# Query preparation by groups of 256 rows, with later groups inside the first attention tiles

## What was changed

A group is two tiles, 256 rows. The rounding before the fp8 product is ordered by single groups. Roots of the third norm, norms, turns and products go by groups; VectorE normalises group 0 itself and adds its bias, ScalarE normalises the others and moves their products out of PSUM, and GpSimd makes their negative means and adds their bias. Ahead of the loop stand the queries of group 0, the product of group 1 and half of that of group 2. The rest of the products, the scales, the rounding, the copies and the turns of groups 1 to 3 stand at fixed heads of tiles 0 and 1. Their rounded parts go to a buffer of their own (`qstage`), and `att` gets a buffer of two tiles. Most removed lines are left out here, since the functions above show them.

```diff
-        qint = ksplit[:, :, :, :].rearrange("p (t h) s d -> p t h (s d)", h=H)
+        qint = ksplit[:, :, :, :].rearrange("p (t h) s d -> p t h s d", h=H)
+        def q_parts(t, n, lo, hi):
+            if t < G:
+                return qint[:, t:t + n, :, lo:hi, :]
+            first = (t - G) % 4
+            return qstage[:, first:first + n, :, lo:hi, :]
+        Q_INTS = (2, 3, 4, 5)
+        Q_COPIES = (1, 3, 5, 7)
+        Q_BIAS_AT = {0: 2, 1: 3, 3: 4, 4: 5, 7: 6, 8: 7}
+        Q_SCALE_AT = {(0, 5): 1, (0, 8): 2, (0, 15): 3}
+        Q_ROUND_AT = {(0, 6): 1, (0, 9): 2, (1, 3): 3}
+        Q_COPY_AT = {(0, 8): (1, 1), (0, 9): (1, 2), (0, 11): (2, 1), (0, 12): (2, 2), (1, 5): (3, 1), (1, 6): (3, 2)}
+        Q_TURN_AT = {(0, 5): 1, (0, 7): 2, (1, 4): 3}
+        Q_MOVE_AT = {2: 2, 6: 3}
...
-        att = krest[:, :, :, :].rearrange("p t h d -> p t (h d)")
+        att = sb("att", [P, 2, D])
+        qstage = krest[:, :, :, :].rearrange("p t h d -> p (t h d)").bitcast(BF16).rearrange(
+            "p (t h s d) -> p t h s d", t=4, h=H, s=4)
...
+        H3_BANKS = [2, 3, 0, 6]
+        Q_BANKS = [4, 6, 7, 7]
...
+            def turn_query(t):
+                sp.wait_ge(qint_ready, Q_INTS[t // G])
+                sp.wait_ge(qcopy_ready, Q_COPIES[t // G])
+                if t >= G:
+                    sp.wait_ge(stage_zeroed, 1)
+                sp.dma_start_transpose(qT[:, t, :, :], q_parts(t, 1, 0, 4).rearrange("p t h s d -> p (t h s d)")).then_inc(
+                    q_turned[t], 16)
...
+                        sp.wait_ge(q_turned[1], 16)
                     sp.dma_start_transpose(rawT[:, w % PAIRS, :, :], prob_of(w)).then_inc(turned[w % PAIRS], 16)
...
+                    if (t, w) in Q_TURN_AT:
+                        for i in range(G):
+                            turn_query(G * Q_TURN_AT[t, w] + i)
+            sp.wait_ge(vn_ready, 1)
+            turn_query(1)
...
+            g.memset(qstage[:, :, :, PARTS, :], 0.0).then_inc(stage_zeroed, 1)
+            def third_root(i):
+                pool.wait_ge(sums3_ready, i + 1)
+                if i == 0:
+                    inverse_root(0, G, rstd3)
+                else:
+                    inverse_root(G * i, G * i + G)
+                    for t in range(G * i, G * i + G):
+                        g.tensor_scalar(nmr[:, t:t + 1], mv[:, t, 0:1], rstd[:, t:t + 1], -1.0,
+                                        ALU.mult, ALU.mult).then_inc(nmr3_ready, 1)
+            def query_scale(i):
+                part = slice(G * i, G * i + G)
+                pool.wait_ge(qdiv_ready, i + 1)
                 g.tensor_scalar(qscale[:, part, :], qdiv[:, part, :], SCALE, None, ALU.mult).then_inc(qinv_ready, 1)
+            def query_bias(t):
+                q2 = qraw[:, t, :, :].rearrange("p h d -> p (h d)")
+                pool.wait_ge(q_moved, t // G)
+                g.tensor_tensor(q2, q2, bq_b[:, :], ALU.add).then_inc(q_biased, 1)
+            third_root(0)
+            third_root(1)
+            third_root(2)
+            query_scale(0)
+            third_root(3)
...
+                if t % G == 0:
+                    pool.wait_ge(qinv_ready, t // G + 1)
                 for u in range(H):
                     exp_bias(t, u)
                     if not (first_tile(t) and u < UNPACK_LAG):
                         unpack(*before(t, u, UNPACK_LAG))
+                    if first_tile(t) and u in Q_BIAS_AT:
+                        query_bias(Q_BIAS_AT[u])
+                    if (t, u) in Q_SCALE_AT:
+                        query_scale(Q_SCALE_AT[t, u])
                     if u in (BIAS_AT, BIAS_AT + 1):
+                        pool.wait_ge(h3_ready, G * (t // G) + G)
...
+            def third_norm(g):
+                for t in range(G * g, G * g + G):
+                    act.wait_ge(nmr3_ready, t - G + 1)
                     a.activation(hs[:, t, :], xs[:, t, :], ACT.Identity, bias=nmr[:, t:t + 1],
                                  scale=rstd[:, t:t + 1]).then_inc(h3_ready, 1)
...
+            def copy_h3(g):
+                copy_group(g, h3T_full, hT, H3_BANKS[g], q_full, h3T_ready)
+            def move_query(g):
+                act.wait_ge(q_full, g + 1)
+                a.copy(qraw[:, G * g:G * g + G, :, :].rearrange("p t h d -> p (t h d)"), ps[:, Q_BANKS[g], :]).then_inc(q_moved, 1)
+            def copy_query(g, i):
+                act.wait_ge(qint_ready, Q_INTS[g])
+                a.copy(q_parts(G * g, G, i, i + 1), q_parts(G * g, G, 0, 1)).then_inc(qcopy_ready, 1)
+            scale_h(0)
+            scale_h(1)
+            scale_h(2)
+            copy_h8(0)
+            scale_h(3)
+            copy_h8(1)
+            scale_o8(0)
+            copy_h8(2)
+            scale_o8(1)
+            copy_h8(3)
+            scale_o8(2)
+            copy_h3(0)
+            scale_o8(3)
             third_norm(1)
...
+            copy_h3(1)
+            third_norm(2)
+            copy_query(0, 2)
+            act.wait_ge(vn_ready, 1)
+            act.wait_ge(qT_full, 1)
+            a.copy(qT[:, 0, :, :].rearrange("p j q -> p (j q)"), ps[:, QT_BANK, :].bitcast(BF16)).then_inc(qT_by_act, 1)
+            copy_h3(2)
+            move_query(1)
+            third_norm(3)
...
+                    if first_tile(t) and u in Q_MOVE_AT:
+                        move_query(Q_MOVE_AT[u])
+                    if first_tile(t) and u == 3:
+                        copy_h3(3)
+                    if (t, u) in Q_COPY_AT:
+                        copy_query(*Q_COPY_AT[t, u])
...
+            def add_ffn(g):
                 dve.wait_ge(o8_ready, g + 1)
                 v.tensor_tensor(tokens_of(xs, g), tokens_of(xs, g), o8[:, g % 2, :], ALU.add).then_inc(x2_ready, 1)
                 dve.wait_ge(x2_ready, g + 1)
...
+                group_sums(g).then_inc(sums3_ready, 1)
+            def query_part(g):
+                return slice(G * g, G * g + G)
+            def query_scale(g):
+                part = query_part(g)
+                step(v.tensor_reduce(qmax[:, part, :], qraw[:, part, :, :], AX.X, ALU.max, apply_absolute_value=True))
+                v.tensor_scalar(qdiv[:, part, :], qmax[:, part, :], 1.0 / 127.0, 1e-8 / SCALE, ALU.mult, ALU.max).then_inc(qdiv_ready, 1)
+                dve.wait_ge(qdiv_ready, g + 1)
+                v.reciprocal(qinv[:, part, :], qdiv[:, part, :]).then_inc(dve_done, 1)
+                n[0] += 1
+                return n[0]
+            def query_round(g, scaled):
+                part = query_part(g)
+                dve.wait_ge(dve_done, scaled)
+                step(v.tensor_tensor(qraw[:, part, :, :], qraw[:, part, :, :],
+                                     qinv[:, part, :].unsqueeze(3).broadcast_to([P, G, H, HD]), ALU.mult))
+                if g == 0:
+                    for r in range(KT):
+                        dve.wait_ge(keys_turned[r], 32)
+                if g == 1:
+                    dve.wait_ge(stage_zeroed, 1)
+                if g == 3:
+                    dve.wait_ge(q_turned[G], 16)
+                    dve.wait_ge(q_turned[G + 1], 16)
+                for i in range(2 if g == 0 else 1):
+                    v.tensor_scalar(q_parts(G * g, G, i, i + 1), qraw[:, part, :, :].unsqueeze(3), ROUND, ROUND,
+                                    ALU.add, ALU.subtract).then_inc(qint_ready, 1)
+            take_exponent(0)
+            dve.wait_ge(dve_done, n[0])
+            add_unit(0)
+            take_exponent(1)
+            dve.wait_ge(dve_done, n[0] - 1)
+            subtract_unit(0)
+            dve.wait_ge(dve_done, n[0])
+            add_unit(1)
+            take_exponent(2)
+            dve.wait_ge(dve_done, n[0] - 1)
+            subtract_unit(1)
+            dve.wait_ge(dve_done, n[0])
+            add_unit(2)
+            take_exponent(3)
+            dve.wait_ge(dve_done, n[0] - 1)
+            subtract_unit(2)
+            add_ffn(0)
+            dve.wait_ge(dve_done, n[0])
+            add_unit(3)
+            dve.wait_ge(dve_done, n[0])
+            subtract_unit(3)
+            dve.wait_ge(rstd3, 1)
+            norm_tiles(0, G, h3_ready)
+            add_ffn(1)
+            add_ffn(2)
+            dve.wait_ge(ld_b, 48)
+            dve.wait_ge(q_full, 1)
+            v.tensor_tensor(qraw[:, 0:G, :, :].rearrange("p t h d -> p t (h d)"),
+                            ps[:, Q_BANKS[0], :].rearrange("p (t d) -> p t d", d=D),
+                            bq_b[:, :].unsqueeze(1).broadcast_to([P, G, D]), ALU.add).then_inc(qraw_ready, 1)
+            dve.wait_ge(qraw_ready, 1)
+            query_round(0, query_scale(0))
+            add_ffn(3)
             dve.wait_ge(vn_ready, 1)
             v.tensor_scalar(vals[:, :, :], vq[:, :, :], ROUND, ROUND, ALU.add, ALU.subtract).then_inc(vals_ready, 1)
+            q_scaled = {}
...
+                    if (t, u) in Q_SCALE_AT:
+                        i = Q_SCALE_AT[t, u]
+                        dve.wait_ge(q_biased, G * i)
```

(80 more changed lines are left out.)

## The computation

```python
x = x + L0_xattn(layernorm(x), tokens, ctx, ctx, ctx)      # gated experts, by token id
h = layernorm(x)
s = max(abs(h)) / 448                                      # one scale for all rows
x = x + (e4m3(h / s) @ e4m3(w8).T * (s * s_w)).astype(bf16)
q = (layernorm(x) @ Wq + bq).reshape(1, 1024, 16, 16) * 0.25
k, v = split(ctx @ Wkv + bkv)                              # 1024 keys
q, k = fq(q, axis=-1), fq(k, axis=-1)                      # 8 bit, one scale per row and head
v = fq(v, axis=keys)
p = fq_unsigned(softmax(q @ k.T))                          # 8 bit, 0 to 255
x = x + (p @ v) @ Wp + bp
x = x + layernorm(x) @ ternary(W).T + b
```

## Baseline

| | before |
|---|---|
| median of 3 runs | 311.8 us (311.62 to 314.02) |
| profiled execution, its own time | 311.21 us |
| its span in the profile | 309.3 us |
| PE / DVE / ACT / POOL busy | 70% / 83% / 66% / 57% |
| DVE maximum of the scores (L969), 128 times | 152.4 us |
| ACT exponentials (L639), 128 times | 153.2 us |
| POOL unpacking (L473), 128 times | 78.9 us |

### One profiled run, no edit

The page is one execution under the profiler, slowest core; times in us unless marked ns, Lnnn a source line. Parts: engine busy times, 40 slices in busy tenths (PEclk is TensorE's granted clock), DMA queues, the critical chain, the costliest instruction groups (busy, mean ns, idle before and its releaser), DMA issues.

```text
span 309.3 us, 6042 instructions
## 1 busy us (share of the span) xinstructions
PE 215.7 (70%) x2042; PEld 149.0 (48%) x2072; DVE 255.4 (83%) x393; ACT 203.5 (66%) x352; POOL 175.3 (57%) x354
## 2 busy tenths in 40 slices
PE   4893189756526865587777787877877787776890
PEld 3441057544313751055555555555555555555670
DVE  2560969988869498979999999999999999999550
ACT  1100022544485736799999999999999999995020
POOL 2270242638742101377777767777777777786744
PEclk9999557999756795779999999999999999999787
DMA  7935000005999909979989899899989899899011
GB/s 248 305 110 153 1 1 2 0 0 95 178 197 178 170 0 180 177 146 168 149 172 165 161 155 155 155 159 147 175 160 158 162 169 150 160 155 156 17 52 68
DMA packets 133806, 41.03 MB, mean 133 GB/s; under 512 B 126352, under 2 KB 132880, under 8 KB 133776
## 3 DMA queue, kind: packets, MB, share of 16 engines
q1 hardware_dynamic: 131680, 37.24, 68.2%
q0 software_dynamic: 768, 2.10, 1.9%
q10 hardware_dynamic: 1328, 1.32, 1.3%
HBM read 5.25 MB, written 2.10 MB: 24 GB/s over the span
## 4 chain that ended last, share of the span: by engine, by line
ACT 24%; POOL 21%; DVE 18%; issue 16%; PE 12%; DMA 8%; POOLq 0%; ACTq 0%; DVEq 0%
ACT ctxT L639 11%; ACT ctx L639 11%; POOL gates L473 11%; POOL ebias L462 4%; DMA ksplit<-in_x 3%; PE ps L1155 3%; POOL scratch L406 2%; DMA xs<-scratch 2%; DMA ksplit<-ctxT 2%; POOL rstd L412 2%; DVE nmax L969 2%; PE ps L1284 1%; PE ps L1266 1%; POOL out L499 1%; DVE xs L862 1%
## 5 line engine op out<-in xcount | busy, mean ns | idle before, releaser
L969 DVE TENSOR_REDUCE nmax<-ps 128x1 f32<-128x1024 f32 x128 | 152.4, 1218 | 5.7 <-PE ps L1284 4.2
L1284 PE MATMUL ps<-keysT,kv 128*128 128x512 bf16 x226 | 74.3, 403 | 38.8 <-ACT ctx L639 22.3
L473 POOL CAST gates<-ksplit 128x512 int16<-128x512 uint8 x128 | 78.9, 618 | 10.2 <-DMA ksplit<-ctx 2.5
L639 ACT ACTIVATE ctx<-ps,ebias,qscale 128x1024 uint8<-128x1024 f32 x64 | 76.7, 1202 | 4.4 <-POOL ebias L462 4.4
L639 ACT ACTIVATE ctxT<-ps,ebias,qscale 128x1024 uint8<-128x1024 f32 x64 | 76.5, 1200 | 1.2 <-POOL ebias L462 1.2
L462 POOL TENSOR_SCALAR ebias<-nmax,qscale 128x1 f32<-128x1 f32 x128 | 33.9, 265 | 41.3 <-DVE nmax L969 38.0
L1306 PEld LDWEIGHTS ps<-identb 128*128 128x128 bf16 x400 | 30.9, 99 | 24.7 <-POOL gates L473 1.5
L1306 PE MATMUL ps<-identb 128*128 128x128 bf16 x400 | 39.2, 221 | 0.9 <-POOL gates L473 0.9
L1284 PEld LDWEIGHTS ps<-keysT,kv 128*128 128x128 bf16 x256 | 15.0, 98 | 49.5 <-ACT ctx L639 25.4
L532 ACT COPY hT<-ps 128x256 f32<-128x256 f32 x11 | 4.1, 371 | 46.0 <-PE ps L1147 46.0
L1313 PE MATMUL ps<-vals,gates 128*128 128x16 f16 x512 | 22.4, 170 | 0.4 <-POOL gates L473 0.4
(11 more groups left out here) (187 smaller groups left out, 336.3 us busy)
## 6 DMA issues: line engine op xcount, KB each, us to landing
keysT<-zeros SPq DMA_DIRECT2D x4, 512.0 KB, 8.2
ctx<-in_ctx SPq DMA_DIRECT2D x2, 512.0 KB, 4.8
ksplit<-in_x ACTq DMA_DIRECT2D x1, 1024.0 KB, 10.8
xs<-scratch SPq DMA_DIRECT2D x1, 1024.0 KB, 5.6
wkv_s<-in_L_xattn_Wkv SPq DMA_DIRECT2D x1, 512.0 KB, 8.0
ksplit<-ctx SPq DMA_TRANSPOSE x32, 3.7
ksplit<-ctxT SPq DMA_TRANSPOSE x32, 3.8
bkv_b<-in_L_xattn_bkv ACTq DMA_DIRECT2D x1, 256.0 KB, 11.3
```

The costliest lines, as they stand in the source:

```text
L473: g.tensor_copy(byteT[:, w % PT, part, :, :], rawT[:, w % PAIRS, part, :].bitcast(U8).rearrange("p b (q j) -> p b j q", j=2)).then_inc(unp ...
L639: a.activation(probs, s_in, ACT.Exp, bias=ebias[:, u % 4:u % 4 + 1], scale=qscale[:, t, u:u + 1], accum_out=lsum[:, t, u:u + 1]).then_inc( ...
L969: v.tensor_reduce(nmax[:, u % 4:u % 4 + 1], score_banks(k, u), AX.X, ALU.max, negate=True).then_inc(max_ready, 1)
L1284: last = m.matmul(ps[:, bank + b, :], qT[:, t, u // 2, :], keysT[:, u % 2, u // 2, 512 * b:512 * b + 512], start=True, stop=True)
```

## On the chip

New time over old: 1.0148, so slower.

| | before | after |
|---|---|---|
| median | 311.71 us (311.26 to 314.02, 4 runs) | 316.38 us (314.54 to 319.20, 4 runs) |
| ratio, 95% interval | | 1.0148 (1.0107 to 1.0188) |
| profiled execution, its own time | 311.21 us | 319.20 us |
| its span | 309.3 us | 317.5 us |
| VectorE reads the scale of all rows (`hinv`) | 86.94 us | 89.76 us |

A forecast was written before the change was run, and what follows sets the result against it. The prediction took a serial chain to bound the start and VectorE the loop. A start 7 us shorter less a loop 5.5 us longer saved about 1.5 us, giving 310.3 us, range 306.3 to 315.0.

The forecast's parts named there:

- The start: Serial chain before the loop: with three of four groups' rounding taken out, first head maximum at 112 us, 7 us earlier.
- The loop: Loop over the tiles: the moved work comes back there and makes it 5.5 us longer.
- VectorE's work: In the loop: rounding of three groups at about 2.0 us each adds 6 us to VectorE.
- The idle time: First tile of the loop: VectorE's 2.8 us of idle time absorbs 1.5 us of the added work.
- The stops: In the loop: stops of ScalarE and TensorE lose 1 us.
- The other side: Loop: VectorE's and ScalarE's insertions do not overlap; grows 10 us, start gains 7, time 315 us; slower by over 1%: 0.21.

## Review

### Why the prediction was wrong

The main cause of the 4.7 us (316.38 against 311.71 us) is the work that the change moved into the first tiles of the loop. There the changed kernel took 72.60 and 73.21 us in two traces, from the first head maximum to a mark at the end of the third tile, against 64.21 us before. With all of that work left out of the loop the same stretch took 63.73 us and the kernel 308.9 us, ratio 0.987 (0.978 to 0.996). The start gained 3.5 us, too little to pay for it.

**The time.** I forecast 310.3 us, 306.3 to 315.0, and gave slower by over 1% a chance of 0.21. The time was 316.38 us. The sum was a start shorter by 7 us less a loop longer by 5.5 us, and both terms were off in the same direction: the start gained 3.5 us, and the loop grew by 9.8 us (171.58 against 161.83 us from the first to the last head maximum).

**The start: 7 us expected, 3.5 us measured in the changed kernel's two traces (28.36 and 28.52 us, against 31.88, from `hinv`, where VectorE reads the scale of all rows, to the first maximum).** The step was that three of the four groups' rounding and turning leave the chain ahead of the loop. The mechanism was right, the size was not. Two things were not in it:

- TensorE's clock. From 88 to 108 us the changed kernel's TensorE was granted 0.50 of full speed, 1.2 GHz; it worked 0.9 us of each of the first two 4 us, and from 96 us on 2.6 to 3.3 us of each 4. The product of group 0 took 3.78 us, 104.90 to 108.68, and VectorE waited 3.14 us for it. In a run with only the turns of the loop left out, the same code up to this point, the granted clock was 1.00, 2.4 GHz, from 104 to 108 us and the same product took 1.99 us; the first maximum then came 26.08 us after `hinv`. TensorE's work before was about the same in executions of either kind: of the two 4 us from 92 to 100 us it worked 2.3 and 1.7 us in this one, and 2.1 and 1.7 us in one with nothing added in the loop, whose product took 3.76 us. The product in the changed kernel and in the run without the turns:

```profile
104.90 3.78 PE L1383 MATMUL ps<-wq_s,hT 128*128 128x256 f32 x8 [0.67 <-ACT hT L653]
```

```profile
103.44 1.99 PE L1379 MATMUL ps<-wq_s,hT 128*128 128x256 f32 x8 [0.68 <-ACT hT L650]
```

Four of the seven traces of changed kernels have this faster start, 25.9 to 26.1 us, and three the slower, 28.4 to 28.6 us; so the start gained 5.8 or 3.4 us against the one trace of before, in step with what the clock did. The Trainium skill, TensorE: Matmul & The Clock Gate, What you observe, shows matmuls of one shape issued first slowly and then almost twice as fast; the traces agree, with 3.78 and 1.99 us for the same product.
- A clearing of the new buffer for the rounded queries on GpSimd, 0.95 us right behind its long product, under VectorE's first masking:

```profile
86.79 4.50 POOL L474 TENSOR_TENSOR vq<-kv,vinv 128x2048 f32<-128x2048 f32 x1
91.23 0.95 POOL L477 MEMSET krest<- 128x1024 bf16 x1
```

```profile
90.72 1.73 DVE L979 TENSOR_SCALAR gates<-gates 128x512 int32<-128x512 int32 x1 [0.73 <-ACT gates L630]
```

The same masking took 0.84 us in the kernel before and takes 0.42 us undisturbed. It ends 0.27 us after the clearing, and before the change it ended 0.28 us after the product. Read so, the clearing put 0.9 us onto the chain of the start. The Trainium skill, SBUF — State Buffer, Terms, says that VectorE and GpSimd take a shared pair of ports in turn, each for a whole instruction; by that rule VectorE's instruction waits for both of GpSimd's, and the two ends fit it. No run here moved the clearing away, so its price is read from rows and not shown by a run.

**The loop: 5.5 us expected, 9.8 us measured, 8.4 us of it in the first three tiles (10.2 and 9.0 us in a second trace).** The growth was the sum of 6 us of VectorE's work, 1.5 us less for its idle time in the first tile, and 1 us more for stops. Term by term, in the first three tiles and against the changed kernel with nothing added there:

- VectorE's work. The 2.0 us a group were half of what a batch of two groups had taken. Undisturbed, a group takes 2.32 us, as the instructions take more than half for half the elements (0.68 of 1.22, 0.43 of 0.69, 0.35 of 0.55 us), and its durations add up to 7.5 us. VectorE's busy time grew by 6.2 and 6.5 us only, as instructions without a gap between them overlap in the profile. This term was near.
- The idle time. With VectorE's work alone in the loop the three tiles grew by 6.0 us and VectorE's busy time by 6.0 us; it was idle for 3.1 us with the work and without it (0.5 us less in the first tile, 0.6 us more in the second). The idle time absorbed nothing. That 6.0 is 1.5 less than 7.5, as forecast, is luck: the instructions overlap.
- The stops. In the two traces of the changed kernel VectorE was idle for 5.4 and 6.3 us, 2.3 and 3.2 us more than with nothing added, where 1 us was forecast. The computing of the other engines, left alone in the loop, made 4.6 us, and on top of VectorE's 1.0 us (7.0 together, one trace each).

**What was missing was the DMA queue.** I priced engines only. The turns of tiles 1 to 7 ran before at the start of the loop, when the first transposes of probabilities were only just due (115.16 to 125.7 us, the first of those at 125.80); there they cost at most about 0.5 us, by the first tile's 24.22 us against 23.71 with nothing added. The change puts six of them among those transposes, and 8.7 us of queue time arrive in a stage where a pair of transposes every 4.9 us already takes 3.6 to 4.4. Left alone in the loop, with no computing, the turns made the first three tiles 4.8 us longer; on top of the computing they made them 2.1 us longer (72.9 against 70.8), and the whole kernel's ratio went from 1.000 (0.996 to 1.005) to 1.014 (1.005 to 1.022). The delay reaches ScalarE through GpSimd, which unpacks and makes the biases in order: with only the turns added, a wait of GpSimd of 2.75 us came back as one of VectorE of 2.91 us. So the step that failed is the price of 1 us for all stops, with the DMA queue at nothing, and the 1.5 us of idle time taken off.

The Trainium skill, DMA: Bandwidth & Descriptors, Issuing engines are not separate DMA queues, says that the queues of several engines share the same DMA engines; here all transposes are on one queue, and no run tried another.

**The other side.** I had named a growth of 10 us and 315 us, by VectorE's and ScalarE's insertions not overlapping. The size of the growth nearly came, the reason did not: in the first three tiles VectorE's computing and that of the other engines, ScalarE's with it, overlap (7.0 us together, 10.6 as a sum of their costs alone), and 2.1 us more are the queue.

**What stays open.** Ahead of `hinv`, unchanged code took 87.3 to 89.8 us in seven traces of changed kernels and 86.94 us in the one of before. From the third tile's end to the eighth's, all changed kernels, also that with nothing added in the loop, took 1.1 to 2.9 us more than the 100.85 us of before (that one 103.77 us), with single waits for a transpose of the probabilities. No run was made for either, and with one trace of before it can't be said whether they belong to the change. TensorE's granted clock was 0.93 in the second tile in the three traces with the turns and 1.00 in the second tile of before; it was 0.92 with VectorE's computing alone. Whether this clock adds to the price of the turns, or only follows the waits, no run separates. Nor did any run put the turns elsewhere.

### What to carry to other kernels

Work moved out of a start and into a loop is only hidden if the loop's bounding engine can use its idle time for it. Here VectorE had 2.8 us idle in the first tile; 7.5 us of instructions were added, 6.0 us came back as time, and over three tiles its idle time stayed at 3.1 us. Idle time that is waiting for other engines can't be counted as room. To see what was paid, split the stretch into the bounding engine's busy and idle time. Count every queue that moves along, the DMA queue too: a transfer that was nearly free before the loop costs in it, when an in-order engine waits for the transfer behind it. Before such a move, compare the start's gain, link by link and at the slower of TensorE's two clocks, with the full price in the loop.

### What the runs showed of the hardware

- The same code had two lengths of start, 25.9 to 26.1 and 28.4 to 28.6 us, by when TensorE's granted clock rose from 1.2 to 2.4 GHz: the product of 1.99 us took 3.73 to 3.78 us at the lower one. The difference of some 2.5 us compares with a gain of 3.4 or 5.8 us of the start.
- With a product and a clearing of 0.95 us on GpSimd beside it, a 0.42 us instruction of VectorE lasted 1.73 or 1.74 us in all seven traces of changed kernels, and 0.84 us in the kernel before, where the clearing is missing.
- Transposing DMAs of a tile's queries took 2.6 to 3.2 us for two in the busy queue, and 10.53 us for seven before the change. Waits of GpSimd of 1.2 to 2.8 us for that queue went through ScalarE and TensorE and came back to VectorE as waits of up to 2.9 us.
- Halving VectorE's instructions did not halve their time: 1.22 us became 0.68 (maximum and product on 1024 and 512 elements a partition), 0.69 became 0.43 (the rounding of the same), 0.55 became 0.35 (the reciprocal on 64 and 32).
